# A selective scan reworked in half chunks, with decay factors in PSUM and one engine making all scan inputs

## The diff under test

Each chunk is worked in two halves of two channel blocks, so that the unit of the stage is one state of one half: 32 units a chunk, 256 in all. `dA` no longer lies in SBUF; ScalarE writes it into a ring of three PSUM banks (`ps_a`), one bank for one scan, which the smaller sums of a half (two banks instead of four) leave room for. B, spread over the partitions, is kept in SBUF for all 16 states (`b_all`), and both halves read it there. GpSimd makes `dBx` for all blocks, three units deep, and also `u`; VectorE makes neither. The carried state is copied by ScalarE instead of GpSimd. The front of the next chunk is put at fixed units (the `_AT` tables), with softplus, `delta`, `u` and the output gate done by halves. After each silu ScalarE loads the one table set that holds both Exp and Ln. The loops over the chunks are written out, and the resets between sequences become part of the written-out program.

```diff
+    HALVES = 2
+    DH = DB // HALVES
+    STEPS = HALVES * NST
+    UNITS = CHUNKS * STEPS
+    RING, DRIVES = 3, 3
...
+    B_AHEAD = 4
+    X_AT, Z1_AT, XP_AT, LOW_AT, DT_AT, Z0_AT = (1, 3, 5, 7), (9, 11), 18, 20, (21, 23, 25, 27), (29, 31)
+    TAP_AT = tuple(3 * j + 3 + h for j in range(DB) for h in range(2))
+    ADD_AT = tuple(3 * j + a for j in range(DB) for a in (5, 6, 6))
+    SILU_X_AT, SILU_Z1_AT, SILU_Z0_AT = (14, 16), 22, 2
+    SOFT_AT, DELTA_AT = (24, 28), (27, 31)
+    U1_AT, U0_AT = 2, 29
...
+        dt_in = sb("dt_in", [RANK, TC])
+        sp = sb("sp", [P, DH, TC])
         delta = sb("delta", [P, 2, DB, TC])
...
+        u = sb("u", [P, DB, TC])
+        dBx = sb("dBx", [P, DRIVES, DH, TC])
+        h = sb("h", [P, 2, DH, TC])
+        hc = sb("hc", [P, 2, DH, TC])
+        b_all = sb("b_all", [P, NST, TC])
+        yg = sb("yg", [P, HALVES, DH, TC])
         h_in = sb("h_in", [P, NST, DB])
...
+        ps_y = pb("ps_y", [P, DH, TC])
+        ps_a = pb("ps_a", [P, RING, TC])
+        ps_b = pb("ps_b", [P, TC])
+        ps_c = pb("ps_c", [P, 1, TC])
         ps_f = pb("ps_f", [P, TC])
...
+        def parts_of(q):
+            return q // STEPS, q // NST % HALVES, q % NST
+
+        def carries(q):
+
+            return q // STEPS % PER_SEQ < PER_SEQ - 1
...
+            def spread_c(q):
+                c, _, n = parts_of(q)
+                nc.tensor.matmul(ps_c[:, 0, :], sel[:, NST + n, :], dbc[:, c % 2, :],
                                  start=True, stop=True).then_inc(c_ready.sem, 1)
...
+            def sum_states(q):
+                c, hv, n = parts_of(q)
+                if n == 0 and q:
+                    pe.wait_ge(ygated.sem, ygated.at(0, HALVES * c + hv))
+                for i in range(DH):
+                    last = nc.tensor.matmul(ps_y[:, i, :], idn[:, :], hc[:, q % 2, i, :], start=n == 0, stop=n == NST - 1)
                 last.then_inc(reduce_done.sem, 1)
+                if n == 1:
+                    for i in range(DH):
+                        d = hv * DH + i
+                        nc.tensor.matmul(ps_y[:, i, :], skip[:, d, :], xc[:, c % 2, d, :], start=False, stop=False)
...
+            for q in range(UNITS):
+                c, hv, n = parts_of(q)
+                k, v = c + 1, q % STEPS
...
+                if hv == 0 and n + B_AHEAD < NST:
+                    spread_b(c, n + B_AHEAD)
+                elif hv and k < CHUNKS and n + B_AHEAD >= NST:
+                    spread_b(k, n + B_AHEAD - NST)
...
+                if v in Z1_AT:
+                    j = DH + Z1_AT.index(v)
+                    in_proj(use_of("z1", c, j), c, DB + j)
+                if k < CHUNKS:
+                    if v in X_AT:
+                        j = X_AT.index(v)
+                        if j == 0:
+                            pe.wait_ge(xt_ld[k % 2].sem, xt_ld[k % 2].at(k // 2))
+                        in_proj(use_of("x", k, j), k, j)
+                    elif v == XP_AT:
+                        x_proj(k)
+                    elif v in DT_AT:
+                        dt_proj(k, DT_AT.index(v))
+                    elif v in Z0_AT:
+                        j = Z0_AT.index(v)
+                        in_proj(use_of("z0", k, j), k, DB + j)
+                pe.wait_ge(hc_done.sem, hc_done.at(q))
+                if q + 1 < UNITS:
+                    spread_c(q + 1)
+                sum_states(q)
...
+            def exp_tables():
+                nc.scalar.preload_act_table_set("natural_log_exp_and_others")
...
             def take_b(c, n):
                 act.wait_ge(b_ready.sem, b_ready.at(c, n + 1))
...
+                if c:
+                    act.wait_ge(dbx_done.sem, STEPS * (c - 1) + NST + n + 1)
+                nc.scalar.activation(b_all[:, n, :], ps_b[:, :], ACT.Copy).then_inc(b_taken.sem, 1)
+
+            def decay(s):
+                if s >= UNITS * DH:
+                    return
+                c, hv, n = parts_of(s // DH)
+                d = hv * DH + s % DH
+                if n == 0 and s % DH == 0:
+                    act.wait_ge(delta_ready.sem, delta_ready.at(c, hv + 1))
+                if s >= RING:
+                    act.wait_ge(scan_done.sem, s - RING + 1)
+                nc.scalar.activation(ps_a[:, s % RING, :], delta[:, c % 2, d, :], ACT.Exp,
+                                     scale=neg_a[:, d, n:n + 1]).then_inc(dA_ready.sem, 1)
+
+            def carry(q):
+                _, hv, n = parts_of(q)
+                act.wait_ge(scan_done.sem, scan_done.at(q))
+                nc.scalar.activation(h_in[:, n, hv * DH:(hv + 1) * DH], h[:, q % 2, :, TC - 1], ACT.Copy).then_inc(carry_done.sem, 1)
...
+            for q in range(UNITS):
+                c, hv, n = parts_of(q)
+                k, v = c + 1, q % STEPS
+                decay(DH * q + RING)
+                if v == 0:
+                    evac_z("z0", c, DH - 1)
+                if v - 1 in Z1_AT:
+                    evac_z("z1", c, DH + Z1_AT.index(v - 1))
+                if k < CHUNKS:
+                    if v - 1 in X_AT:
+                        evac_x(k, X_AT.index(v - 1))
+                    elif v - 1 in DT_AT:
+                        evac_dt(k, DT_AT.index(v - 1))
+                    elif v - 1 == Z0_AT[0]:
+                        evac_z("z0", k, 0)
+                    if v - 1 == XP_AT:
+                        evac_xp(k)
+                decay(DH * q + RING + 1)
+                if carries(q):
+                    carry(q)
+                if hv == 0 and n + B_AHEAD < NST:
+                    take_b(c, n + B_AHEAD)
+                elif hv and k < CHUNKS and n + B_AHEAD >= NST:
+                    take_b(k, n + B_AHEAD - NST)
+                if v == SILU_Z0_AT:
+                    silu_z(c, 0)
+                    exp_tables()
+                if v == SILU_Z1_AT:
+                    silu_z(c, 1)
+                    exp_tables()
+                if k < CHUNKS:
+                    if v in TAP_AT:
+                        i = TAP_AT.index(v)
+                        for t in range(2):
+                            tap(k, i // 2, 2 * (i % 2) + t)
+                    if v in SILU_X_AT:
+                        silu_x(k, SILU_X_AT.index(v))
+                        exp_tables()
+                    for half, at in enumerate(SOFT_AT):
+                        if 0 <= v - at < 3:
+                            softplus(k, half, v - at)
...
+            def drive(q):
+                c, hv, n = parts_of(q)
                 pool.wait_ge(b_taken.sem, b_taken.at(c, n + 1))
+                if q >= DRIVES:
+                    pool.wait_ge(scan_done.sem, scan_done.at(q - DRIVES))
                 if n == 0:
...
+                    pool.wait_ge(u_ready.sem, u_ready.at(c, hv + 1))
+                nc.gpsimd.tensor_tensor(dBx[:, q % DRIVES, :, :], u[:, hv * DH:(hv + 1) * DH, :],
+                                        b_all[:, n:n + 1, :].to_broadcast((P, DH, TC)), ALU.mult).then_inc(dbx_done.sem, 1)
+
+            def make_u(k, hv):
+                blocks = slice(hv * DH, (hv + 1) * DH)
+                pool.wait_ge(delta_ready.sem, delta_ready.at(k, hv + 1))
+                pool.wait_ge(xc_ready.sem, xc_ready.at(k, hv + 1))
+                nc.gpsimd.tensor_tensor(u[:, blocks, :], delta[:, k % 2, blocks, :], xc[:, k % 2, blocks, :],
+                                        ALU.mult).then_inc(u_ready.sem, 1)
...
+            for q in range(UNITS):
+                c, v = q // STEPS, q % STEPS
+                k = c + 1
+                if q + 2 < UNITS:
+                    drive(q + 2)
+                if v == U1_AT:
+                    make_u(c, 1)
+                if k < CHUNKS:
+                    if v == U0_AT:
+                        make_u(k, 0)
+                    if v == U0_AT - 1:
+                        halo(k)
+                    for i, at in enumerate(ADD_AT):
+                        if at == v:
+                            add_tap(k, i // (TAPS - 1), i % (TAPS - 1) + 1)
...
+            def scan(q):
+                c, hv, n = parts_of(q)
+                first = c % PER_SEQ == 0
+                if not first:
+                    dve.wait_ge(carry_done.sem, carry_no[q - STEPS])
+                if q >= 2 and carries(q - 2):
+                    dve.wait_ge(carry_done.sem, carry_no[q - 2])
+                dve.wait_ge(dbx_done.sem, dbx_done.at(q))
+                for i in range(DH):
+                    s, d = q * DH + i, hv * DH + i
+                    dve.wait_ge(dA_ready.sem, s + 1)
+                    nc.vector.tensor_tensor_scan(h[:, q % 2, i, :], ps_a[:, s % RING, :], dBx[:, q % DRIVES, i, :],
+                                                 0.0 if first else h_in[:, n, d:d + 1], ALU.mult, ALU.add
+                                                 ).then_inc(scan_done.sem, 1)
+
+            def weigh(q):
+                dve.wait_ge(c_ready.sem, c_ready.at(q))
+                dve.wait_ge(scan_done.sem, scan_done.at(q))
+                if q >= 2:
```

(285 more changed lines are left out.)

224 lines of the change are left out of this document (46 added, 178 removed).

## What the kernel has to compute

```python
def _L0_attn_ref(x, W_in, W_conv, W_xproj, W_dt, b_dt, A_log, D, W_out):
    xz = x @ W_in.T
    xc, z = jnp.split(xz, 2, axis=-1)
    ...
    xc = silu(xc)
    dbc = xc @ W_xproj.T
    dlt = dbc[..., :DT_RANK]
    Bm = dbc[..., DT_RANK:DT_RANK + D_STATE]
    Cm = dbc[..., DT_RANK + D_STATE:]
    delta = jax.nn.softplus(dlt @ W_dt.T + b_dt)
    A = -jnp.exp(A_log)
    deltaA = jnp.exp(delta[..., None] * A)
    deltaBx = delta[..., None] * Bm[:, :, None, :] * xc[..., None]

    def step(h, inp):
        dA, dBx, c = inp
        h = dA * h + dBx
        return (h, jnp.einsum('bdn,bn->bd', h, c))
    ...
    y = ys.swapaxes(0, 1) + xc * D
    y = y * silu(z)
    return y @ W_out.T
...
x = _layernorm(x + _L0_attn_ref(x, ...), axis=-1)
x = _layernorm(x + _L0_ffn_ref(x, ...), axis=-1)
x = _layernorm(x + _L1_attn_ref(x, ...), axis=-1)
x = _layernorm(x + _L1_ffn_ref(x, ...), axis=-1)
```

## Baseline

| what | value |
|---|---|
| time, median of 3 runs | 5528.66 us (5524.86 to 5541.57) |
| profiled execution, its own time | 5532.01 us |
| its span in the trace | 5530.1 us |
| busy: TensorE, VectorE, ScalarE, GpSimd | 4519.3, 3957.2, 2801.8, 1833.4 us |
| last VectorE instruction of the scan stage begins | 1322.41 us |

### Its profile

How to read it: one execution, slowest core, us unless ns; L and a number is a source line. 1 busy time by engine, 2 the same in 40 slices (tenths; PEclk the granted TensorE clock), 3 DMA queues, 4 the chain that set the end, 5 groups by cost and what they waited for, 6 DMA issues and landing times. The chain is left out here.

```text
span 5530.1 us, 87386 instructions
## 1 busy us (share of the span) xinstructions
PE 4519.3 (82%) x20368; PEld 3100.4 (56%) x20369; DVE 3957.2 (72%) x7882; ACT 2801.8 (51%) x6578; POOL 1833.4 (33%) x1942
## 2 busy tenths in 40 slices
PE   5777776676999976899999999999977758889860
PEld 2223332233666633688888888888855536666640
DVE  5999999997666655788888888888855522222239
ACT  4555555543222200788888888888831124444430
POOL 3444444442000000212211112122137756666651
PEclk7888888888999999899999999999988879999985
DMA  1000000001111143210101101011122234444448
GB/s 35 12 12 11 0 12 11 12 12 62 37 35 36 38 167 129 52 42 26 43 25 37 42 25 43 25 44 36 32 84 70 70 106 128 133 125 134 131 146 276
DMA packets 280318, 344.93 MB, mean 62 GB/s; under 512 B 122177, under 2 KB 211897, under 8 KB 274187
## 3 DMA queue, kind: packets, MB, share of 16 engines
q1 hardware_dynamic: 239227, 259.28, 15.6%
q0 software_dynamic: 36416, 80.81, 4.9%
q10 hardware_dynamic: 4608, 4.20, 0.2%
HBM read 238.91 MB, written 107.36 MB: 63 GB/s over the span
## 5 line engine op out<-in xcount | busy, mean ns | idle before, releaser
L1448 DVE TENSOR_TENSOR probsT<-ps_t,probsT 128x512 fp32r<-128x512 f32 (+3 forms) x1280 | 779.3, 609 | 138.0 <-ACT probsT L1388 116.8
L1224 PE MATMUL ps_s<-kbuf,qbuf 128*128 (+1 forms) x2602 | 770.9, 381 | 71.8 <-POOL qbuf L1334 36.4
L1380 ACT ACTIVATE probs<-ps_s,negm 128x512 f32<-128x512 f32 (+3 forms) x1297 | 811.3, 626 | 29.4 <-DVE negm L1441 28.4
L1249 PE MATMUL ps_o<-probsT,vbuf 128*128 128x512 f32 (+3 forms) x2560 | 815.6, 402 | 6.9 <-ACT folding L1394 6.3
L1388 ACT ACTIVATE probsT<-ps_t 128x512 fp32r<-128x512 f32 (+3 forms) x1280 | 685.4, 535 | 258.7 <-PE ps_t L1237 234.7
L1428 DVE TENSOR_REDUCE pmax<-ps_s 128x1 f32<-128x512 f32 (+3 forms) x1301 | 777.3, 600 | 50.2 <-PE ps_s L1224 25.8
L459 DVE TENSOR_TENSOR_SCAN h<-dA,h_in,dBx 128x512 f32<-128x512 f32 x512 | 748.2, 1520 | 2.7 <-DVE hc L467 1.8
L1237 PE MATMUL ps_t<-idn,probs 128*128 128x128 f32 x4352 | 696.2, 275 | 13.8 <-DVE probsT L1448 13.8
L1237 PEld LDWEIGHTS ps_t<-idn,probs 128*128 128x128 f32 x4352 | 518.4, 142 | 135.0 <-DVE probsT L1448 40.9
L1332 POOL CAST qbuf<-qstage 128x512 fp32r<-128x512 f32 x132 | 81.1, 614 | 1538.5 <-DMA qstage<-q_scr 1010.2
L212 PE MATMUL ps_y<-hc,idn 128*128 128x512 f32 x1024 | 565.0, 703 | 9.4 <-DVE hc L467 9.4
(11 more groups left out here) (220 smaller groups left out, 7623.3 us busy)
## 6 DMA issues: line engine op xcount, KB each, us to landing
parts<-y SPq DMA_DIRECT2D x36, 1024.0 KB, 5.1
qstage<-q_scr SPq DMA_DIRECT2D x264, 128.0 KB, 2.9
w_gu<-W_guT SPq DMA_DIRECT2D x64, 384.0 KB, 3.5
at<-attn SPq DMA_DIRECT2D x34, 512.0 KB
q_scr<-rot SPq DMA_DIRECT2D x64, 256.0 KB
attn<-ostage SPq DMA_DIRECT2D x128, 128.0 KB, 2.0
w_d<-W_downT SPq DMA_DIRECT2D x64, 192.0 KB, 3.9
xt<-x_T SPq DMA_DIRECT2D x20, 512.0 KB
```

Of the source, the lines that this page charges most:

```text
L1224: last = nc.tensor.matmul(ps_s[:, u % RING, 0:w], qbuf[:, BAND * s + j, :], kbuf[:, bass.ds(kslot, 1), part, c * CW:c * CW + w], start=par ...
L1249: last = nc.tensor.matmul(ps_o[:, lo:], vbuf[:, kb, :, :], probsT[:, g % SLOTS, part, lo:], start=kb == 0 and part == 0, stop=kb == BAND * ...
L1380: nc.scalar.activation(probs[:, k, at:at + n, :], ps_s[:, u % RING, 0:n * P], ACT.Exp, bias=negm[:, tile, :], accum_out=sums[:, s, j, c:c ...
L1448: nc.vector.tensor_tensor(probsT[:, g % SLOTS, 1, lo:], ps_t[:, t % 2, lo:], probsT[:, g % SLOTS, 0, lo:].bitcast(F32), ALU.subtract).then ...
```

## Timing with the edit

Faster: a run takes 4.7% less time than it did.

The kernel takes 5272.02 us (median of 8 runs, 5262.62 to 5280.81) against 5529.87 us for the kernel before (8 runs beside them), a ratio of 0.9531 with a 95% interval of 0.9515 to 0.9548. The profiled execution has a span of 5266.8 us, 263.3 us less than before.

What follows compares the result with a forecast made beforehand. VectorE was taken to bound the scan stage. Moved work and cheaper scans, less 18 and 13 us, save about 275 us net; bursts give back about 40, leaving 235: 5295 us, between 5240 and 5400.

Steps and rivals of the forecast that it cites:

- The scan's speed: Scan stage, VectorE: with dA in PSUM, 512 scans keep 1.20 us beside GpSimd, 614 instead of 748.2 us, 134 us less.
- The moved work: Scan stage: the drive (dBx) of two blocks, 154.7 us, and u, about 18 us, go from VectorE to GpSimd.
- What was given back: Scan stage: 18 us for weighings, 13 us of waiting for own scans, about 40 us for in-order bursts.
- more and shorter weighings: Scan stage, VectorE: 256 weighings of about 1.21 us instead of 128 of 2.288, giving back 18 us.
- VectorE waiting for its own scans: Scan stage: about 0.1 us of waiting in each of 128 more units, giving back 13 us.
- bursts on the other engines: In-order silu, softplus, taps, projections and 128 more spreads of C should give back about 40 us.
- TensorE's projections at a granted clock of 0.84: Projections on TensorE at that clock, one of the in-order bursts that together should give back about 40 us.
- The strongest case against a gain: Scan stage: three banks too short, two activations of about 0.7 us in line per unit, 360 us, about 5615 us; slower 0.05.

## Afterwards

### Why the prediction was right

The forecast was 5295 us, and the kernel went from 5529.87 to 5272.02 us, 23 us below it and inside the range of 5240 to 5400 us.

**Main cause.** VectorE bounds the scan stage (busy 1235.71 of 1252.54 us before, 948.69 of 1000.84 us after), so its work is the time. It lost 287 us, and three terms make 281 of them: 173 us of products that GpSimd now makes, and 128 us because the scan, with the decay factors in PSUM, no longer takes turns with GpSimd, less 19 us of longer weighing (the product of the states with C). The second part is also what makes the first one pay. With the decay factors put back in SBUF and everything else as in the changed kernel, the median scan took 2226 ns instead of 1275 ns and the kernel 5615 us, slower than the original. With the scan's input products moved in the original kernel, decay factors in SBUF, the median scan took 2217 ns and the kernel 5675 us. Only both together give 5272 us. A kernel with the decay factors in PSUM and all products left on VectorE was not run, and neither were the halves, the deeper buffers and ScalarE's copy of the carried state by themselves; what they add is known only from the sum of VectorE's busy and idle time.

**The scan's speed.** The forecast was that a scan with its decay factors in PSUM keeps its speed beside GpSimd. It was read from two groups of four scans in the original trace, 4.80 us beside an idle GpSimd and 7.72 us beside a busy one, and from products with one operand in PSUM that kept their time beside GpSimd. It was put at 134 us and measured 127.7 us: the 512 scans took 620.5 us, 1.21 us each and not 1.20. The Trainium skill says the same in "SBUF — State Buffer", section "Who interferes with whom": a VectorE instruction with two SBUF inputs contends with a GpSimd instruction that reads SBUF, and one with at most one SBUF input, outside its "2-port perf modes", does not. The traces here agree: scans with both tensor inputs in SBUF take from 1250 to 3315 ns, with one in PSUM from 1255 to 1283 ns. By the same page, section "SBUF: two separate sides", the later one of the two waits until the first has finished; with the decay factors back in SBUF, a pair of scans that met a GpSimd product with 1.27 us left took about 1.1 us longer, which is nearly that.

**The moved work.** The forecast put it at 154.7 us of `dBx` products and 18 us for `u`; both left VectorE in full. With one of each two blocks of `dBx` made on VectorE again, these products took 187.0 us and the kernel 5421 us.

**What was given back.** The forecast allowed 18 us for more and shorter weighings (19.4 us measured), 13 us for VectorE waiting for its own scans and 40 us for bursts on the other engines. VectorE's idle time grew by 35.3 us in all, from 16.8 to 52.2 us: 32.8 us of waits for TensorE and ScalarE came in, about 8 us more were spent ahead of the weighings without such a wait, and some 5.5 us of small waits of before fell away. The allowance of 53 us was thus too large by about 18 us. One concern in it, TensorE's projections at a granted clock of 0.84, did not come true as feared: TensorE's longest wait for a weighing was 2.4 us instead of 6.8, it was granted a mean of 0.96 in the stage instead of 0.83, and its matmuls of the state sum took a mean of 623 instead of 703 ns. No run tests by itself that the shorter waits raised the clock; with the decay factors back in SBUF, the same units with a longest such wait of 4.3 us were granted 0.82.

**What was left out.** The stage also starts 11.5 us earlier. About 7 us of this come from gate projections that no longer stand ahead of the first chunk's other work (VectorE's step on `dbc` begins at 40.63 instead of 47.64 us), 2.5 us from `u`, which VectorE no longer makes between `delta` and its first work on a state, and 2 us from the steps between. This and the smaller give-back are 29 us. The scans and weighings gained 8 us less than forecast, which leaves 21 of the 23 us between forecast and time; the rest is small terms that were not followed up.

**The strongest case against a gain** was that three banks of decay factors are too short a ring, with every scan waiting for its factor and a time of about 5615 us. It did not happen: VectorE waited for decay factors in 8 places, 15.2 us in all, and even with a ring of two banks the kernel took 5286.65 us. (That the run with decay factors in SBUF also took 5615 us is a coincidence; there the scans hardly waited, they ran slowly.)

**What the change did not bring.** The one table set for Exp and Ln saved the loads of the softplus (9 ahead of its Ln before, none after), but the silus took more than that: before, the two silus of a chunk stood side by side and shared their loads, and now each of four has one before and one after it. From the start to the end of the scan stage ScalarE loads tables 63 times instead of 36, at 1283 ns each. It showed in VectorE's waits for decay factors at only one unit of each chunk, for ScalarE, busy 696 of 1000.84 us, does not bound the stage.

### What to carry to other kernels

When VectorE bounds a stage and GpSimd has room, look first at where the operands of VectorE's instructions lie: one with two SBUF inputs was held up by GpSimd, one with an input in PSUM was not, so putting one operand in PSUM is what made moving work to GpSimd pay here. Before moving work, compare the same instruction with GpSimd idle and busy, by its fastest, mean and slowest time (1249, 1520 and 2236 ns for the scan of the kernel before; the median, 1259 ns, hid it). The difference is a price that can grow with what you move: with all `dBx` products on GpSimd the median itself was 2217 ns. A ring that feeds an in-order consumer needs depth for the producer's longest burst, not for its mean: two banks cost about 15 us here, with intervals that just overlap, and three left 15 us of waits for decay factors.

### What the runs showed of the hardware that was not expected

A scan with a constant start value is cheaper than one that reads it from SBUF: 1214 against 1275 ns (medians, changed kernel), on 128x512 f32 beside the same GpSimd work. Over the 384 scans that read one, it is an estimated 23 us.

PSUM as the source of a scan's first input cost next to nothing: the fastest scan took 1255 ns from PSUM and 1249 to 1250 ns from SBUF.
